# Four row panels kept in PSUM, reread blocks of a row made together, halves balanced by step

## The edit

Rows 12 to 15 get a PSUM bank each, in which all their products are summed; they are never gathered, and in the last step ScalarE copies the bank to SBUF (`stage`). Three banks instead of four rotate for the other rows. A reread block of column 6, 8 or 10 is multiplied one step later, in one bank with the block of the next column of its row, and one gather takes both; those of columns 12, 13 and 14 are multiplied in the last step with the block of column 15. The number of split halves of a step now comes from `split_quota`, and a reread block that comes late is wholly split. The high and low parts of y have four buffers, and xin has one instead of two. In the last step the order of turning, statistics and normalising follows the number of products since a panel's end.

```diff
 LEAD = 4
-BANKS = 4
+BANKS = 3
 LAG = 2
 HI_BUFS = 4
-SPLIT_FROM = 5
-SPLITS = {t: (40 - 5 * (15 - t) // 2) * 3 // 5 for t in range(SPLIT_FROM, 15)} | {15: 9}
-EPI_SLOTS = 4
+SPLIT_FROM = 4
+EPI_SLOTS = 5
+Y_BUFS = 4
+RESIDENT = 4
+LATER = {6: 7, 8: 9, 10: 11, 12: 15, 13: 15, 14: 15}
+TURN_LAG = 2
+STATS_LAG = 4
 
...
+    def __init__(self, r, blocks):
+        self.r, self.blocks = r, blocks
+        self.g = self.bank = self.resident = None
 
 
 class Step:
...
         held, below, again = [], [], []
+        for r in range(row if t >= 0 else 0):
+            due = [c for c in range(r, t + 1) if (c == t if (r, c) in kept else LATER.get(c, c) == t)]
+            if due:
+                item = Item(r, [kept.get((r, c)) or Block(r, c) for c in due])
+                (held if due == [t] and (r, t) in kept else again).append(item)
         if t >= 0:
-            for r in range(t + 1):
-                if (r, t) in kept:
-                    held.append(Item(kept[(r, t)]))
-                else:
-                    again.append(Item(Block(r, t)))
-            below = [Item(Block(r, t)) for r in range(row, np_)]
+            below = [Item(r, [Block(r, t)]) for r in range(row, np_)]
         self.held, self.below, self.again = held, below, again
+        self.items = held + below + again
         self.order = self.arrange()
...
+    def split_quota(self, st):
+
+        if st.t < SPLIT_FROM:
+            return 0
+        gathers = sum(x.r < self.np_ - RESIDENT for x in st.items)
+        products = sum(len(x.blocks) for x in st.items)
+        vector = 0.6 * gathers + 2.4 * len(st.ups) + (5.5 if st.ups else 2.7 * self.np_)
+        tensor = 3.41 * products + (2 if st.ups else 0.64 * self.np_)
+        return max(0, min(2 * products, int((tensor - vector) / 1.557)))
+
...
-            done, count = 0, len(st.held + st.below + st.again)
+            quota = self.split_quota(st)
+            forced = [b for x in st.items for b in x.blocks if b.c < st.t]
+            free = sum(len(x.blocks) for x in st.items) - len(forced)
+            quota, done = max(0, min(quota - 2 * len(forced), 2 * free)), 0
             for kind, e in st.order:
                 pos += 1
...
-                        self.at[e.block] = pos
-                    self.release[e.block] = pos
-                    self.end_of_column[st.t] = e.m + 1
+                    if e.r >= self.np_ - RESIDENT:
+                        e.resident = e.r - (self.np_ - RESIDENT)
+                    else:
+                        e.g = len(self.gathers)
+                        self.gathers.append(e)
+                        e.bank = e.g % BANKS
+                    for b in e.blocks:
+                        b.m = len(self.products)
+                        self.products.append(b)
+                        if b.c < st.t:
+                            split = 2
+                        else:
+                            done += 1
+                            split = done * quota // free - (done - 1) * quota // free
+                        for h in range(2 - split, 2):
+                            b.halves.append((h, len(self.halves)))
+                            self.halves.append(b)
+                        if split:
+                            self.split_end[b.c] = b.m + 1
+                        if split < 2:
+                            self.plain_end[b.c] = b.m + 1
+                        if b not in self.at:
+                            self.loads.append(b)
+                            self.at[b] = pos
+                        self.release[b] = pos
+                        if b.c == b.r - 1:
+                            self.last_lower[b.r] = e
+        final = self.steps[-1]
+        rotating = [x for x in final.items if x.g is not None]
+        self.first_final = rotating[0].g
+        for i, x in enumerate(rotating):
+            x.bank = i % 2
+
+    def bank_free(self, x):
+
+        if x.g >= self.first_final:
+            return max(self.first_final, x.g - 1)
+        return x.g - (BANKS - 1)
 
...
 
-        acc = sb("acc", [P, NP * W])
+        acc = sb("acc", [P, first_resident * W])
         part = sb("part", [P, HALF])
-        xin = sb("xin", [P, 2, W])
+        xin = sb("xin", [P, W])
         y = sb("y", [P, 2, W])
-        y_hi = sb("y_hi", [P, 2, W], F32R)
-        y_lo = sb("y_lo", [P, 2, W], F32R)
+        y_hi = sb("y_hi", [P, Y_BUFS, W], F32R)
+        y_lo = sb("y_lo", [P, Y_BUFS, W], F32R)
         hi = sb("hi", [P, HI_BUFS, HALF], F32R)
         ones = sb("ones", [P, 1])
...
         prod = ps("prod", [P, BANKS * 512])
         row_ps = ps("row_ps", [P, 512])
-        turned = ps("turned", [P, 2, 512])
+        resident = ps("resident", [P, RESIDENT * 512])
 
         slot_loaded = [sem(f"slot_loaded{s}") for s in range(SLOTS)]
-        x_loaded = [sem(f"x_loaded{j}") for j in range(2)]
+        x_loaded = sem("x_loaded")
         xe_loaded = [sem(f"xe_loaded{e}") for e in range(NP)]
         lam_loaded = sem("lam_loaded")
...
-        def bank(m):
-            return prod[:, (m % BANKS) * 512:(m % BANKS + 1) * 512]
+        def bank(x):
+            if x.resident is not None:
+                return resident[:, x.resident * 512:(x.resident + 1) * 512]
+            return prod[:, x.bank * 512:(x.bank + 1) * 512]
 
         def panel(r):
-            return acc[:, r * W:(r + 1) * W]
+            if r < first_resident:
+                return acc[:, r * W:(r + 1) * W]
+            j = r - first_resident
+            return slots[plan.epi[K]][:, j * W:(j + 1) * W]
+
+        def turned(e):
+            return row_ps[:, :] if e % 2 else prod[:, 2 * 512:3 * 512]
 
...
             def load_x(r):
-                if r >= 2:
-                    sp.wait_ge(y_ready, r - 1)
-                sp.dma_start(xin[:, r % 2, :], x_rows[r * P:(r + 1) * P, :]).then_inc(x_loaded[r % 2], 16)
+                if r >= 1:
+                    sp.wait_ge(y_ready, r)
+                sp.dma_start(xin[:, :], x_rows[r * P:(r + 1) * P, :]).then_inc(x_loaded, 16)
 
...
-                for kind, e in st.order:
+                for n, (kind, e) in enumerate(st.order):
                     if kind == "sum":
                         load(e)
-                    elif kind == "mul" and e.block.sum_no is None:
-                        load(e.block)
-                if st.t < 0:
-                    load_x(0)
-                    load_x(1)
-                elif st.t + 2 < NP:
-                    load_x(st.t + 2)
+                    elif kind == "mul":
+                        for b in e.blocks:
+                            if b.sum_no is None:
+                                load(b)
+                    if n == 8 and 0 <= st.t < LAST:
+                        load_x(st.t + 1)
                 if st.t == LAST - 1:
                     for e, x in enumerate(final_items):
-                        before = plan.epi_before[e // K]
-                        if before.item:
-                            sp.wait_ge(multiplied, before.item.m + 1)
-                        else:
-                            sp.wait_ge(summed, before.sum_no + 1)
-                        sp.dma_start(own_x(e), x_rows[x.r * P:(x.r + 1) * P, :]).then_inc(xe_loaded[e], 16)
+                        load_own(e, x)
             for e, x in enumerate(final_items):
                 sp.wait_ge(normed, e + 1)
                 sp.dma_start(out_rows[x.r * P:(x.r + 1) * P, :], own_x(e)).then_inc(stored, 16)
...
-            def product(x):
-                p, b = x.c % 2, x.block
-                pe.wait_ge(y_ready, x.c + 1)
-                if x.m >= BANKS:
-                    pe.wait_ge(gathered, x.m - (BANKS - 1))
+            def product(x, b):
+                p, q = b.c % 2, b.c % Y_BUFS
+                first, last = b is x.blocks[0], b is x.blocks[-1]
+                begins = first and (x.resident is None or b.c == 0)
+                pe.wait_ge(y_ready, b.c + 1)
+                if first and x.resident is None and plan.bank_free(x) > 0:
+                    pe.wait_ge(gathered, plan.bank_free(x))
                 wait_load(pe, b)
-                split = [h for h, _ in x.halves]
+                split = [h for h, _ in b.halves]
                 plain = [k for k in range(K) if k // 2 not in split]
+                done = 0
                 for k in plain:
-                    mm = pe.matmul(bank(x.m), y[:, p, k * D:(k + 1) * D], slots[b.slot][:, k * W:(k + 1) * W],
-                                   start=(k == 0), stop=(not split and k == K - 1))
-                for h, n in x.halves:
+                    done += 1
+                    mm = pe.matmul(bank(x), y[:, p, k * D:(k + 1) * D], slots[b.slot][:, k * W:(k + 1) * W],
+                                   start=(begins and done == 1), stop=(last and done == K),
+                                   skip_group_check=x.resident is not None)
+                for h, n in b.halves:
                     pe.wait_ge(lo_ready, n + 1)
```

(220 more changed lines are left out.)

7 lines of the change are left out of this document (4 added, 3 removed).

## The program it belongs to

```python
def gnn(h, adj, I, lam):                       # h 8192x128, adj 8192x8192, fp32
    lambda_max = 1.0 + relu(lam)
    alpha = (2.0 * lambda_max - 2.0) / lambda_max
    beta = 2.0 / lambda_max
    Ak = alpha * I + beta * adj
    d = Ak.sum(axis=1) ** -0.5                 # inf -> 0
    return (d[:, None] * Ak * d[None, :]) @ h

out = layernorm(x + gnn(x, adj, eye, lam), axis=-1)
```

## Baseline

| | |
|---|---|
| time, median of 3 runs | 985.27 us (984.29 to 985.58) |
| profiled execution | 984.54 us, span 982.8 us |
| PE (TensorE matmul) busy | 872.8 us (89%) |
| DVE (VectorE) busy | 759.6 us (77%) |
| ACT (ScalarE) busy | 197.6 us (20%) |
| DMA | 357.02 MB, mean 363 GB/s |
| chain that ended last | PE 63%, DMA 19%, DVE 12% |

### Profiler output for the unedited kernel

How to read it: one execution, slowest core, us unless ns; L and a number is a source line. 1 busy time by engine, 2 the same in 40 slices (tenths; PEclk the granted TensorE clock), 3 DMA queues, 4 the chain that set the end, 5 groups by cost and what they waited for, 6 DMA issues and landing times.

```text
span 982.8 us, 7580 instructions
## 1 busy us (share of the span) xinstructions
PE 872.8 (89%) x2568; PEld 483.7 (49%) x2568; DVE 759.6 (77%) x1026; ACT 197.6 (20%) x229; POOL 91.5 (9%) x121
## 2 busy tenths in 40 slices
PE   0077797897898999999999999999999999999994
PEld 0033342343443445555555565666565666666542
DVE  6976675676675678879798888988888888786786
ACT  0000000000000000121213132333334344443345
POOL 3000000000000000000000000000000000002476
PEclk9999999999999999999999999999999999999997
DMA  9999999999999999999999999998989898489612
GB/s 366 419 419 420 419 420 419 418 420 421 409 421 418 412 421 404 421 398 422 398 413 398 392 385 361 334 344 311 350 308 351 298 361 329 186 332 409 258 65 75
DMA packets 54326, 357.02 MB, mean 363 GB/s; under 512 B 6160, under 2 KB 6160, under 8 KB 12304
## 3 DMA queue, kind: packets, MB, share of 16 engines
q1 hardware_dynamic: 54288, 356.54, 91.1%
HBM read 352.32 MB, written 4.19 MB: 363 GB/s over the span
## 4 chain that ended last, share of the span: by engine, by line
PE 63%; DMA 19%; DVE 12%; POOL 2%; issue 2%; ACT 1%; SPq 0%; DVEq 0%; POOLq 0%; ACTq 0%
PE prod L337 41%; DMA slot<-adj_dram 19%; PE prod L345 7%; PE prod L346 7%; PE prod L348 6%; DVE part L408 3%; DVE part L407 3%; PE row_ps L354 3%; DVE slot L467 1%; DVE stats L473 1%; DVE acc L422 1%; ACT slot L578 1%; DVE slot_r L415 1%; POOL acc L521 1%; POOL rstd L548 1%
## 5 line engine op out<-in xcount | busy, mean ns | idle before, releaser
L337 PE MATMUL prod<-slot,y 128*128 128x512 f32 x1392 | 630.6, 596 | 38.8 <-DMA slot<-adj_dram 35.2
L337 PEld LDWEIGHTS prod<-slot,y 128*128 128x128 f32 x1392 | 260.8, 190 | 322.6 <-issue 309.4
L571 ACT ACTIVATE hi<-slot 128x1024 fp32r<-128x1024 f32 x164 | 170.6, 1055 | 736.8 <-DMA slot<-adj_dram 606.3
L415 DVE TENSOR_TENSOR slot_r<-slot,hi 128x1024 fp32r<-128x1024 f32 x164 | 200.6, 1232 | 27.5 <-ACT hi L571 26.5
L422 DVE TENSOR_TENSOR acc<-acc,prod 128x512 f32<-128x512 f32 x256 | 173.1, 680 | 53.1 <-PE prod L348 32.6
L407 DVE TENSOR_TENSOR part<-part,slot 128x1024 f32<-128x1024 f32 x120 | 146.6, 1222 | 83.3 <-DMA slot<-adj_dram 81.3
L345 PE MATMUL prod<-hi,y_hi 128*128 128x512 f32 x328 | 178.0, 543 | 7.0 <-DVE slot_r L415 7.0
L408 DVE TENSOR_TENSOR part<-part,slot 128x1024 f32<-128x1024 f32 x120 | 147.7, 1231 | 4.1
L346 PE MATMUL prod<-slot_r,y_hi 128*128 128x512 f32 x328 | 129.0, 393 | 0.0
L348 PE MATMUL prod<-hi,y_lo 128*128 128x512 f32 x328 | 128.1, 391 | 0.0
L345 PEld LDWEIGHTS prod<-hi,y_hi 128*128 128x128 f32 x328 | 61.8, 189 | 55.4 <-issue 25.8
(11 more groups left out here) (36 smaller groups left out, 145.3 us busy)
## 6 DMA issues: line engine op xcount, KB each, us to landing
slot<-adj_dram SPq DMA_DIRECT2D x328, 1024.0 KB, 10.7
xin<-x_dram SPq DMA_DIRECT2D x16, 256.0 KB, 9.8
slot<-x_dram SPq DMA_DIRECT2D x16, 256.0 KB, 7.7
out_dram<-slot SPq DMA_DIRECT2D x16, 256.0 KB, 2.0
lam_sb<-lam_dram SPq DMA_DIRECT2D x1, 0.5 KB, 2.8
```

The source lines that it names most:

```text
L337: mm = pe.matmul(bank(x.m), y[:, p, k * D:(k + 1) * D], slots[b.slot][:, k * W:(k + 1) * W], start=(k == 0), stop=(not split and k == K - 1))
L415: nc.vector.tensor_tensor(slots_r[b.slot][:, cols], slots[b.slot][:, cols], hi[:, n % HI_BUFS, :].bitcast(F32), ALU.subtract).then_inc(lo_ ...
L571: nc.scalar.activation(hi[:, n % HI_BUFS, :], slots[x.block.slot][:, h * HALF:(h + 1) * HALF], ACT.Copy).then_inc(hi_ready, 1)
```

## On the chip

The edit cost 5.7% of the run time.

| | before | after |
|---|---|---|
| time, median | 985.42 us (984.29 to 986.21) | 1041.93 us (1037.76 to 1043.42) |
| ratio, 95% interval | 1 | 1.0568 [1.0535, 1.06] |
| span of the profiled execution | 982.8 us | 1041.6 us |

A forecast was written before the change was run, and what follows sets the result against it. Transfers bound the kernel before about 350 us, TensorE after; 985 - 18 (halves) - 11 (end) + 17 (last step) + 6 (short steps, full VectorE) = 979 us, range 960 to 998.

The forecast's parts named there:

- The counts of halves, gathers and products: Whole plan: split halves 164 to about 228, VectorE additions 256 to about 149, last step's products 16 to 45.
- the loop in the last step: Last step: VectorE waits 4.6 us for GpSimd and ScalarE; rows take 13.4 us, costing 12 us plus 5 for held rows.
- the waits in the other steps: Short steps 12 to 14 and a VectorE filled to over 90% may cost 5 to 8 us.
- the gain at the end: After the last product: only two panels left instead of a queue, so the stretch shrinks by about 10 to 12 us.
- The work that the added split halves take from TensorE: Steps that TensorE bounds: about 50 new halves at 0.33 us save 16 us, perhaps 2 us more earlier.
- The way to the other side: Steps 7, 9, 11 and last: full VectorE delays TensorE, last-step rows 14.5 us, kernel about 996 us; chance of slower 0.32.

## Afterwards

### Why the prediction was wrong

It forecast 979 us, against 985 before, and the kernel took 1041.93. The counts of halves, gathers and products were right, and the loop in the last step was named as a cost. What failed is the size of three terms of the sum: the cost of the loop (12 us, and 5 for five rows whose blocks were kept; over its products' own work the last step lost 46.2 us more than before), the waits in the other steps (5 to 8 us; they cost 34.5) and the gain at the end (10 to 12 us; it was 1.7). The work that the added split halves take from TensorE, 18 us in the sum, was 21.1.

**The main cause: a loop of waits in the last step, about 40 of the 56.5 us.** Each panel's normalisation stands in ScalarE's program ahead of the high half for a later block, and waits there for GpSimd's scales, which wait for VectorE's statistics; VectorE then has no high half to subtract, and TensorE no low half to multiply. With the normalisation moved two blocks back and nothing else changed, the kernel took 1001.55 us, and TensorE's waits for low halves in the last step fell from 34.0 to 6.1 us. The chain of one row in the changed kernel (start us, us, what):

```profile
940.46 0.39 DVE mv L560 x4
...
940.93 1.11 POOL nmean L638
...
942.10 1.08 POOL var_eps L639
...
943.25 1.04 POOL rstd L640
...
945.39 0.86 ACT slot L680 x2
946.25 0.95 ACT hi L663
947.23 1.24 DVE slot_r L490
...
948.60 0.47 PE prod L411
...
957.57 0.39 DVE mv L560 x4
```

The statistics end at 940.85, GpSimd works on the scales until 944.58, ScalarE normalises until 946.25, makes the high half, VectorE the low half, and at 948.60 TensorE goes on: it had waited 3.4 us. The next row's statistics end at 957.96, 17.1 us later. The prediction put a row at 13.4 us (its rows add up to 13.8), with 4.6 us from the statistics' end to the next low half; here these are 6.4 us (940.85 to 947.23). Two things made it longer.

First, GpSimd's two small operations take 1.1 us each, where in the last step before they took 0.23 us with two exceptions. VectorE and GpSimd over the same time, then the same two operations of the changed kernel 82 us earlier, in a gap of VectorE (start us, us, engine, line):

```profile
939.55 0.87 DVE L557 BATCH_NORM_STATS2 stats<-slot 128x6 f32<-128x128 f32 x4
940.46 0.38 DVE L560 BATCH_NORM_AGGREGATE mv<-stats 128x2 f32<-128x6 f32 x4
940.75 2.33 DVE L490 TENSOR_TENSOR slot_r<-slot,hi 128x1024 fp32r<-128x1024 f32 x2
947.23 2.36 DVE L490 TENSOR_TENSOR slot_r<-slot,hi 128x1024 fp32r<-128x1024 f32 x2 [4.15 <-ACT hi L663]
```

```profile
940.93 1.11 POOL L638 TENSOR_SCALAR nmean<-mv 128x4 f32<-128x4 f32 x1 [10.93 <-DVE mv L560]
942.10 1.07 POOL L639 TENSOR_SCALAR var_eps<-mv 128x4 f32<-128x4 f32 x1
```

```profile
858.79 0.23 POOL L638 TENSOR_SCALAR nmean<-mv 128x4 f32<-128x4 f32 x1
859.08 0.23 POOL L639 TENSOR_SCALAR var_eps<-mv 128x4 f32<-128x4 f32 x1
```

While VectorE subtracts the two halves (940.75 to 943.08) GpSimd's operations stretch; in the gap they are short. The trace shows it without exception: of the 64 such operations of the two kernels, the 23 that began during a subtraction of this kind took 1.06 to 1.30 us (two of them in the kernel before), the 41 others 0.23 to 0.24. Before, VectorE mostly waited at this point of the loop, or added from PSUM. More halves put the subtraction there: 1.7 us a row. The Trainium skill, page "SBUF — State Buffer", section "Who interferes with whom", says that a VectorE instruction with two SBUF inputs contends with a GpSimd instruction that reads SBUF; the trace agrees, by 1.11 against 0.23 us.

Second, the wait costs clock. In the same row (columns: stretch and its length, busy us per engine, granted clock, DMA share, GB/s):

```profile
core 0: us, PE busy (x) PEld busy (x) DVE busy (x) ACT busy (x) POOL busy (x), PEclk, DMA share, GB/s
...
950.00:952.00 2.00, 2.00 (x6) 1.52 (x6) 2.00 (x3) 0.04 (x1) 0.00 (x0) 0.50 0.00 0
...
954.00:964.50 10.50, 8.33 (x33) 5.79 (x31) 5.91 (x16) 5.13 (x9) 4.41 (x5) 1.00 0.87 321
```

After the wait of 3.4 us TensorE runs at 0.50, which is 1.2 GHz, and at 1.00 (2.4 GHz) from 954 on. The block behind the wait took 4.58 us. In the row before, the wait at this place was 1.26 us, the clock stayed at 1.00, and the block took 3.02 us and the row 15.6. So the dip costs another 1.6 us; 12.0 us of work with 3.4 and 1.6 makes the 17. The prediction had no term for it. The Trainium skill, page "TensorE: Matmul & The Clock Gate", section "HAM oscillation — how this bites in real kernels", describes such a loop (there with waits for DMA), in which a wait in each round makes the next round start slow; the trace agrees, with a dip to 0.50 at each of the eight waits of 3.4 us, and with the normalisation moved the step's granted clock is 0.96 in place of 0.89.

**"The short steps and a VectorE filled to over 90% may cost 5 to 8 us": they cost 34.5.** What steps 4 to 14 take beyond TensorE's own work (3.44 us a product, 0.33 less for each split half) is called excess here; it grew by so much, from 23.2 to 57.7 us. The quota counts VectorE's work over a step as if it could be spread, but a step's sums come at its start, at two operations of 1.2 us for each block, and low halves stand between them. VectorE of the changed kernel at the start of step 11, its next low half, GpSimd at that time, and TensorE's wait (start us, us, engine, line):

```profile
695.11 1.22 DVE L490 TENSOR_TENSOR slot_r<-slot,hi 128x1024 fp32r<-128x1024 f32 x1
696.25 0.68 DVE L496 TENSOR_TENSOR acc<-acc,prod 128x512 f32<-128x512 f32 x1
696.85 1.22 DVE L483 TENSOR_TENSOR part<-part,slot 128x1024 f32<-128x1024 f32 x1
698.10 1.23 DVE L484 TENSOR_TENSOR part<-part,slot 128x1024 f32<-128x1024 f32 x1
```

```profile
699.24 2.06 DVE L490 TENSOR_TENSOR slot_r<-slot,hi 128x1024 fp32r<-128x1024 f32 x1
```

```profile
698.27 1.94 POOL L619 TENSOR_TENSOR xin<-xin 128x508 f32<-128x508 f32 x1 [9.99 <-DMA xin<-x_dram]
```

```profile
701.44 0.47 PE L411 MATMUL prod<-hi,y_hi 128*128 128x512 f32 x1 [2.44 <-DVE slot_r L490]
```

From 699.0 on TensorE has only a split product to go on with. Its low half stands behind a gather and a block's sum and begins at 699.24; it then takes 2.06 us, 0.8 more than most, beside GpSimd's centring of x. TensorE waits 2.44 us. Over steps 4 to 14 its waits for low halves rose from 2.6 to 20.6 us, which is 18 of the 34.5. The clock is in it too: granted 0.93 from 750 to 800 us and 0.97 from 800 to 850, where before had 1.00, which makes some 5 us by estimate (0.07 and 0.03 of 50 us).

So the added halves saved no time in these steps. With no block deferred and all else of the change in place, 48 halves fewer (15.8 us more work for TensorE) took 20.6 us of excess away, 11.5 of it waits for low halves, and the time went from 1000.74 to 995.78 us; with all deferred and the normalisation moved, 41 fewer (13.5 us) left it no longer, 997.47 against 1001.55 us. In this last pair the excess of steps 4 to 14 fell from 57.9 to 38.7 us: so about 19 of the 34.5 us come from the added halves. With the halves of before and no block deferred it was 30.8: deferring, with its short steps, costs some 8 more, and some 7 have neither cause (one profile each). The 18 us that the prediction takes off for the halves were about right as work (21.1 us for 64 halves) and wrong as time. That VectorE cannot work ahead because only four buffers hold high halves is likely (ScalarE waits there for TensorE to release one), but it was only argued.

**"The stretch after the last product shrinks by 10 to 12 us": it shrank by 1.7**, from 15.0 to 13.3 us. From the end of the last statistics to the end of the kernel it is 6.1 us in both, a part that fewer panels cannot shorten. Ahead of that, the statistics of four panels stood behind the last product before, and took 8.8 us, one behind the other on VectorE; those of the two left take 7.2 us, since VectorE waits for the transposing of each (2.90 and 1.22 us). The other twelve panels had been finished beside the products: the last step ran only 12.3 us over its products' own work, the transposing included (on the page of before TensorE is still full in the slice last but one; only the last is filled by neither).

**The way to the other side was named**, a VectorE that makes TensorE wait and 14.5 us a row, with 996 us; its size was not, since it lacked the stretched GpSimd operations, the clock, and the waits that the sums at the start of a step bring.

**What stays open.** With the loop gone and the halves of steps 4 to 14 put back, all blocks still deferred, the kernel takes 997.47 us, 12.0 more than before. With no block deferred and with the halves of before the kernel still takes 10.3 us more than before. It differs then in the resident panels, three banks for four, one xin buffer, four y buffers, five slots for the end. The excess that remains is spread (2.8 us in steps 0 to 3, 2.3 in 6 to 11, 4.4 in 12 to 14, 2.1 behind the last product); which of them brings it was not tried.

### What to carry to other kernels

An engine's work can be balanced over a step and still come late: ask for each engine's program in what order its work stands, and whether the piece that the bottleneck needs next stands behind a wait for a third engine. When one helper engine serves both the stream that feeds TensorE and the finishing of results, put the finishing so far back in its program that what it waits for is long done. And if in the trace every engine has idle time, look for the loop before counting work.

### What the runs showed of the hardware

GpSimd's 128x4 operations of 0.23 us took 1.06 to 1.30 us whenever they began while VectorE subtracted two SBUF operands, in all 23 cases of the two kernels. Each of the eight waits of 3.4 us in the last step came with a dip of TensorE to 1.2 GHz, for 1.6 us more in the row shown; the row with a wait of 1.26 us had none. The prediction had counted neither.
